# Decay attention of the first block: who negates the row maxima, and what the scores wait for

### What does this kernel compute?

```python
# _L0_attn_ref, cut; x is one batch element here, d = 256
latent_kv = (k + v) @ W_down_kv
k_rec, v_rec = latent_kv @ W_up_k, latent_kv @ W_up_v     # split into 16 heads
scores = einsum('hqd,hkd->hqk', qh, k_rec) / sqrt(d)
decay = exp(-0.01 * abs(t[:, None] - t[None, :]))         # 512 x 512
attn = softmax(scores * decay)    # exp(s - max of the row) over its sum
out = einsum('hqk,hkd->hqd', attn, v_rec)                 # heads joined, then @ W_o
```

### What does the change do?

A new semaphore `max_found` counts the maxima as the reductions find them. In the decay mode the next quad's scores wait for it instead of for `max_ready`. VectorE no longer negates. GpSimd does it in `decay_gpsimd`, two tiles at a time, after the second and the fourth reduction of a quad, and releases `max_ready`, for which the exponentials still wait. Two new waits guard the two-deep buffers of maxima, and GpSimd's widening of the inverse sums now stands between its negations.

```diff
@@ quads_tensor
-                        nc.tensor.wait_ge(max_ready, 4 * n)
+                        nc.tensor.wait_ge(max_found if at.mode == "decay" else max_ready, 4 * n)
...
-                    nc.tensor.wait_ge(max_ready, 4 * at.quads)
+                    nc.tensor.wait_ge(max_found if at.mode == "decay" else max_ready, 4 * at.quads)
@@ quads_vector
+                    if at.mode == "decay" and n >= 2:
+                        nc.vector.wait_ge(max_ready, 4 * n - 4)
...
-                            v.step(nc.vector.tensor_tensor_reduce(
+                            nc.vector.tensor_tensor_reduce(
                                 at.t[:, n % 2, e, 0:kw], bank(e)[:, 0:kw], factor, 1.0, -LOWEST, op, ALU.max,
-                                at.mx[:, c:c + 1]))
-                            if e >= 2:
-
-                                nc.vector.wait_ge(dve_step, v.count - (e == 2))
-                                two = slice(4 * (n % 2) + 2 * (e - 2), 4 * (n % 2) + 2 * (e - 1))
-                                nc.vector.tensor_scalar(at.nmx[:, two], at.mx[:, two], -1.0, None, ALU.mult
-                                                        ).then_inc(max_ready, 2)
+                                at.mx[:, c:c + 1]).then_inc(max_found, 1)
@@ new
+        def decay_gpsimd(at):
+
+            for n in range(at.quads):
+                if n >= 2:
+                    nc.gpsimd.wait_ge(exp_ready, 4 * (n - 1))
+                for half in range(2):
+                    nc.gpsimd.wait_ge(max_found, 4 * n + 2 * half + 2)
+                    two = slice(4 * (n % 2) + 2 * half, 4 * (n % 2) + 2 * half + 2)
+                    nc.gpsimd.tensor_scalar(at.nmx[:, two], at.mx[:, two], -1.0, None, ALU.mult).then_inc(max_ready, 2)
+                if n >= NI and n % NI == 0:
+                    inverse_gpsimd(at, n // NI - 1)
+            inverse_gpsimd(at, at.groups - 1)
@@ block0, gpsimd
-                for g in range(A.at.groups):
-                    inverse_gpsimd(A.at, g)
+                decay_gpsimd(A.at)
```

More of the change, by code:

```diff
@@ L278, in build @@
         max_ready = sem("max_ready")
+        max_found = sem("max_found")
         exp_ready = sem("exp_ready")
```

### What does the profiler show before the change?

How to read it: one execution, slowest core, us unless ns; L and a number is a source line. 1 busy time by engine, 2 the same in 40 slices (tenths; PEclk the granted TensorE clock), 3 DMA queues, 4 the chain that set the end, 5 groups by cost and what they waited for, 6 DMA issues and landing times.

```text
span 8280.4 us, 107971 instructions
## 1 busy us (share of the span) xinstructions
PE 6966.4 (84%) x37528; PEld 4156.2 (50%) x37536; DVE 4898.6 (59%) x11072; ACT 4106.1 (50%) x9454; POOL 1505.0 (18%) x884
## 2 busy tenths in 40 slices
PE   7888888888887878888888888888888887888888
PEld 4544554554554545555454555545555554454445
DVE  5555555565566777877777777754554444444454
ACT  4444444443455666765767676633343333333443
POOL 0000000000003333634335363300000000000000
PEclk9999999999998889989988898889999998989899
DMA  1000000000001010100001010010000005445554
GB/s 59 4 3 6 4 3 6 4 4 6 4 4 55 25 32 28 36 27 28 25 28 36 27 32 28 25 50 9 6 6 8 7 6 141 108 125 141 132 134 113
DMA packets 214114, 315.07 MB, mean 38 GB/s; under 512 B 10112, under 2 KB 143360, under 8 KB 211712
## 3 DMA queue, kind: packets, MB, share of 16 engines
q1 hardware_dynamic: 213520, 307.19, 13.1%
HBM read 205.17 MB, written 102.50 MB: 37 GB/s over the span
## 4 chain that ended last, share of the span: by engine, by line
PE 69%; DVE 14%; ACT 9%; issue 6%; DMA 1%; DVEq 0%; SPq 0%; another core or an unknown queue 0%; ACTq 0%
PE psum L607 13%; PE psum L1380 11%; PE psum L1044 7%; PE psum L774 6%; PE psum L1366 5%; PE psum L783 5%; PE psum L815 4%; PE psum L1057 4%; PE psum L1882 4%; ACT arena L911 3%; DVE arena L866 3%; PE psum L761 2%; ACT arena L898 2%; PE psum L796 2%; PE psum L1785 1%
## 5 line engine op out<-in xcount | busy, mean ns | idle before, releaser
L911 ACT ACTIVATE arena<-arena 128x512 f32<-128x512 f32 (+3 forms) x2304 | 1390.4, 607 | 165.2 <-DVE arena L863 95.8
L1464 POOL TENSOR_TENSOR arena<-arena 128x1024 f32<-128x1024 f32 x512 | 1222.9, 2391 | 1139.3 <-DVE arena L1520 1133.1
L1520 DVE TENSOR_TENSOR_SCAN arena<-arena,psum 128x512 f32<-128x512 f32 x960 | 1163.8, 1218 | 81.6 <-PE psum L1366 13.3
L783 PE MATMUL psum<-const,arena 128*128 128x128 f32 x6912 | 1037.3, 289 | 102.7 <-ACT arena L898 73.9
L783 PEld LDWEIGHTS psum<-const,arena 128*128 128x128 f32 x6912 | 777.4, 146 | 564.3 <-ACT arena L911 309.0
L1380 PE MATMUL psum<-arena,const 128*128 128x512 f32 x2048 | 1048.4, 604 | 0.0
L1366 PEld LDWEIGHTS psum<-const,arena 128*128 128x128 f32 x3840 | 507.0, 148 | 600.9 <-issue 545.2
L774 PE MATMUL psum<-arena 32*128 32x512 f32 (+6 forms) x4608 | 638.0, 555 | 177.4 <-DVE arena L866 105.5
L866 DVE CUSTOM_DVE_ANT_0 arena<-psum,edge 128x512 f32<-128x512 f32 (+3 forms) x1280 | 602.4, 527 | 231.6 <-PE psum L774 231.1
L607 PE MATMUL psum<-arena 128*128 128x512 f32 (+6 forms) x1552 | 652.2, 568 | 89.9 <-SPq L341 34.8
L1366 PE MATMUL psum<-const,arena 128*128 128x128 f32 x3840 | 606.0, 286 | 109.8 <-ACT arena L1437 109.8
(11 more groups left out here) (195 smaller groups left out, 8834.3 us busy)
## 6 DMA issues: line engine op xcount, KB each, us to landing
arena<-bc_mid SPq DMA_DIRECT2D x272, 256.0 KB, 3.3
rel_mid<-arena SPq DMA_DIRECT2D x32, 1026.0 KB, 12.4
arena<-rel_mid SPq DMA_DIRECT2D x32, 1024.0 KB, 5.5
rel_mid<-arena SPq DMA_DIRECT2D x32, 770.0 KB, 8.7
arena<-rel_mid SPq DMA_DIRECT2D x32, 768.0 KB, 5.0
rel_mid<-arena SPq DMA_DIRECT2D x32, 514.0 KB, 8.4
arena<-rel_mid SPq DMA_DIRECT2D x32, 512.0 KB, 3.9
x_sb<-x_mid SPq DMA_DIRECT2D x27, 512.0 KB, 3.8
```

The lines of the kernel that those rows point to most:

```text
L783: last = nc.tensor.transpose(ring_bank(s)[:, kb * P:(kb + 1) * P], at.t[:, (n - 1) % 2, e, kb * P:(kb + 1) * P], ident)
L911: nc.scalar.activation(strip, strip, ACT.Exp, scale=1.0 if at.mode == "decay" else -1.0, bias=at.nmx[:, 4 * (n % 2) + e:4 * (n % 2) + e + ...
L1464: nc.gpsimd.tensor_tensor(sc.hc[:, k % 4], sc.hs[:, k % 3], sc.c_all[:, k // 2 % 4].rearrange("p (o s) -> p o s", o=1).to_broadcast([P, NH ...
L1520: nc.vector.tensor_tensor_scan(sc.hs[:, k % 3, e], sc.da[:, q % 6], addend, 0.0, ALU.mult, ALU.add).then_inc(scan_done, 1)
```

### How fast was the old version?

| what | value |
|---|---|
| median of 3 runs | 8279.7 us (8278.05 to 8285.55) |
| the profiled execution | 8282.18 us, span 8280.4 us |
| mean granted TensorE clock | 0.919 of full speed |
| TensorE matmul busy | 6966.4 us (84%) |
| VectorE busy | 4898.6 us (59%) |
| ScalarE busy | 4106.1 us (50%) |
| GpSimd busy | 1505.0 us (18%) |
| chain that ended last | PE 69%, DVE 14%, ACT 9%, issue 6% |

### Did it help?

About level: a run takes 0.37% less time than it did.

The changed kernel took 8250.2 us (8248.0 to 8254.6), the kernel before 8280.3 in the same comparison; the ratio is 0.9963 with a 95% interval of 0.995 to 0.9976. The profiled spans are 8280.4 and 8245.9 us.

The account below looks back on a forecast made before the run. No engine's throughput was taken to bound the decay attention, but a chain of waits over two quads. 64 shorter passages (22 to 26 us) plus a few us from earlier scores and copies gave 8254 us, range 8236 to 8270.

Parts of the forecast that it names:

- The main cause: Decay attention, first block: a quad's first negation waits behind VectorE's third reduction; on GpSimd the exponential begins 0.35 to 0.4 us sooner.
- 0.35 to 0.4 us less per passage, 64 passages, 22 to 26 us: Decay attention's quad loop: exponentials begin near 99.8 instead of 100.16, once per 8.84 us, 8 times per batch element.
- the estimate of 0.1 to 0.2: GpSimd's new small negation in the decay attention: 0.1 to 0.2 us, plus about 0.1 us handing over on both sides.
- Earlier scores and VectorE's relief: Decay attention, head group starts: scores start some 0.2 us earlier, VectorE's copies some 0.3; a few us more.
- The rival of a slow GpSimd: Decay attention's negation: GpSimd instruction with two semaphores costs 1.1 us instead of 0.35, giving 8305 us; slower had chance 0.05.

### Why was the prediction right?

The time was forecast at 8254 us, faster, and is 8250.2. The mechanism is the forecast one; part of the gain is not. Point by point:

**The main cause is the one named.** Before, the first negation of a quad stood in VectorE's order behind the third reduction, and the exponentials began 0.73 us after the second reduction had ended. With GpSimd it is 0.43 us. That this link pays is shown by putting it back alone: with two idle instructions ahead of GpSimd's first negation the step took 0.75 us again, and the undisturbed stretch of the decay attention (GpSimd's first to last widening of inverse sums in a batch element, at full clock throughout) went from 56.44 us to 58.66; before the change it was 58.43. The kernel then took 8269.7 us, only 11.8 below the kernel before, where the whole change gives 30.1. With only the next quad's scores made to wait for the negated maxima again, the stretch was 56.64 us and the kernel took 8252.1; with VectorE's two instructions put back beside GpSimd's, 56.28 us and 8253.6.

**"0.35 to 0.4 us less per passage, 64 passages, 22 to 26 us".** Each passage gave 0.30 us: GpSimd's instruction of 0.214 us lies just above the estimate of 0.1 to 0.2, the hand-over took 0.22 us on both sides together instead of about 0.1, and so the link costs 0.43 us and not 0.35. The count of passages was right behind the first quads: the chain of waits passes the link twice in each head group, though not every 8.84 us but 6.97 and 12.99 us apart by turns. Per batch element the changed code gave 1.99 us in the undisturbed stretch and 0.99 in the first five quads at a like clock, and lost 0.08 between the two: 23.1 us in eight batch elements. 64 x 0.30 would be 19; the sum reaches the forecast 22 to 26 us only with what the earlier scores and VectorE's relief add.

**"Earlier scores and VectorE's relief matter where the chain changes engine at the start of a head group; a few us more".** The size held, the place mostly did not. In the stretch that holds the later head groups the earlier scores are worth 0.20 us and VectorE's relief nothing. They pay in the first five quads of a batch element: 0.38 us there are lost when the scores wait for the negated maxima again, 0.35 when VectorE negates as well, 0.33 when the first negation is late. The three together (1.06) are about the 0.99 us gained.

**What no step of the forecast had: TensorE's clock.** 11.4 of the 34.5 us between the profiled executions are not explained by the decay attention. Most of it, 7.5 us, is the preparation of the second attention (from its rotation to the first inverse of its sums), whose code is the same. It takes 26.8 us at full clock and 27.7 to 29.0 where the clock falls to half within it; before, it fell there in every batch element. What TensorE did in the rotation ahead of it was no different: 17.76 us busy of 19.50 before, and in the changed kernel 17.75 ahead of an element at full clock and 17.76 ahead of one at 0.88. The Trainium skill says in "TensorE: Matmul & The Clock Gate", section "What's actually happening", that a gate sets the clock by how busy the array has been recently. That the array's load matters the traces can't contradict, but here the load ahead was alike and the clock was not. Where the code falls in time bears on it: delaying the old kernel by 0.83 us per batch element, with nothing gained, also brought the preparation to 26.8 us in seven of eight, and the 6.6 us of delay did not show in the total (8282.0 us). Delaying it by about half as much left the preparation at 27.7 to 29.0. So 7.5 of the 34.5 us come from the clock in the preparation and not from the shorter link itself; 2.4 lie between the second attention and the next batch element's first reduction, where the clock also falls, and the rest is spread. Why the clock falls at just those moments stays open. This part of the gain was luck for the forecast, but the forecast did not need it: 8280.3 less the 23.1 us of the changed code is about 8257 us, within its range of 8236 to 8270 as well.

**The rival of a slow GpSimd**, by which the time would have risen, needed 1.1 us for the instruction and its two semaphores. They cost 0.43 us, and the 256 instructions lie between 212 and 218 ns, beside reductions that keep their spacing of 0.61 us. The Trainium skill, in "SBUF — State Buffer", section "SBUF: two separate sides", has VectorE and GpSimd lock a shared port against each other only where VectorE's instruction runs in a two-port mode or has two operands in SBUF. These reductions have one operand in PSUM, and the trace agrees: they took 0.69 us each before and after. Whether they run in a two-port mode no row shows.

### What carries over to other kernels?

A small instruction that several engines wait for should not stand behind a long one in an engine's order: look at the gap between the end of the instruction that made its input and its own start (here 0.53 us), and give it to an engine with time to spare if instruction and hand-over together (here 0.43 us) end sooner than the old place does (0.73 us). A gain of some tenths of a per cent should be split by stage before it is credited: compare a stretch that runs at full clock in every repetition, and look for stages with unchanged code that moved too. Here an experiment that put the one link back inside the changed kernel said more than one that took a single part of the change into the old one.

### What did the runs show of the hardware that I had not expected?

- A GpSimd instruction on 128x2 takes 0.214 us, begins 0.16 to 0.18 us after the VectorE instruction that it waits for, and follows another of its kind after about 0.17 us. Handed over at once, it let ScalarE start 0.30 us sooner than VectorE's own negation of 0.17 us, which had to wait behind 0.6 us of other work.
- The granted clock fell to half in the same code in some batch elements and not in others: after the change it took from 307.6 to 312.2 us from one batch element's first reduction to the next one's, while the undisturbed stretch was constant to 0.02 us.
- A delay need not show in the total: 0.83 us more in each of eight batch elements of the old kernel left it unchanged (ratio 0.9988 to 1.0007), because the preparation of the second attention took 10.3 us less there, at full clock in most elements.
- With VectorE's two negations put back beside GpSimd's, the stretch of quads was 0.16 us shorter than without them (56.28 and 56.44 us). The cause was not sought.
